# K and V projected for all node tiles before Q, and an expert block whose weights stand still while its rows move

### What does this kernel compute?

```python
x = x + gnn(layernorm(x), src, dst, edge_type_64, ...)   # 3125 nodes x 256, 50000 edges sorted by dst
x = x + ffn(layernorm(x), ...)                           # 16 experts, two per node, hidden 512
# gnn: enh = x + 0.1 * query_emb
Q, K, V = enh @ Wq + bq, enh @ Wk + bk, enh @ Wv + bv    # 4 heads x 64
scores = einsum(Q[dst], K[src] + 0.2 * rel_w[type]) / 8  # softmax over the edges of each dst
agg = segment_sum(softmax * V[src]); nodes without edges keep V
out = layernorm(msgs @ Wo + bo + x) * gamma + beta
# ffn, of each chosen expert e: gate * ((silu(x @ w1[e]) * (x @ w2[e])) @ w3[e])
```

### What does the change do?

In the first stage, K and V of all 25 tiles are projected, biased and stored; Q follows, in three groups of tiles (0 and 1, 2 to 7, 8 to 24) between which PE does its products for the edge tables. The rows of x are loaded into places of the ring that the first four quads' gathers don't use, by nine transfers for three, and `enhance` writes its result over them, where Q's products read them again. Q goes through four PSUM banks; DVE takes over POOL's two subtractions (`rest_of_q`, `low_piece`). The 26th tile is no longer projected. The marks (`breaks`) move to the end of DVE's first oct, and the links (`links`) to the end of its second.

In the expert stage DVE copies w1 and w2 of each block into one of two fixed buffers (`w_block`, 2048 columns fp32), and PE uses them as the stationary operand, 128 x 128 at a time, with the 128 turned rows moving. The hidden rows then come out already turned, so `turn_hid` and `copy_ht` go. DVE writes its product straight where w3's products read it. Rows have three buffers, gathered two blocks ahead, PE's loop has six blocks a turn for two, and PE reads its register for w3 ahead of each `second_half`. An expert without rows gets one block.

```diff
--- before.py
+++ after.py
...
-X_PARTS = ((0, 4), (4, 13), (13, 26))
+X_PARTS = ((0, 3), (3, 12), (12, 25))
+X_RUN = 3
 assert NODE_TILES % SLOT_TILES == 0
...
+        def x_tile(t):
+            lane, run, u = t // (4 * X_RUN), t % (4 * X_RUN) // X_RUN, t % X_RUN
+            return ring[:, lane, (STRIDE * run + 2 + u) * D:(STRIDE * run + 3 + u) * D]
...
+        xg = flat[:, WB * WX + 2 * HID:WB * WX + 2 * HID + XB * D].rearrange("p (b n) -> p b n", b=XB)
+        w_block = flat[:, WB * WX + 2 * HID + XB * D:WB * WX + 2 * HID + XB * D + 2 * 2 * KC * HID].rearrange("p (b n) -> p b n", b=2)
...
                 s_ev.wait(pool, t)
-                kv = kvq[:, t % NS, 0:2 * D]
...
             def gather_x(b):
-                f_tx.wait(pool, b - 2)
-                pool.indirect_dma_start(xg[:, b % 2, :], None, x3_table, bass.IndirectOffsetOnAxis(ap=slot_i[:, b:b + 1], axis=0)).then_inc(s_xg[b % 2], 16)
+                f_tx.wait(pool, b - XB)
...
+            def rest_of_q(t):
+                s_high.wait(v, t)
+                s_lo.wait(v, t - 3)
+                v.tensor_tensor(rest[:, t % 3, :], q_bank(t), q3[:, t, 0:D], ALU.subtract).then_inc(s_rest.sem, 1)
+
+            def low_piece(t):
+                s_mid.wait(v, t)
+                v.tensor_tensor(q3[:, t, 2 * D:3 * D], rest[:, t % 3, :], q3[:, t, D:2 * D], ALU.subtract).then_inc(s_lo.sem, 1)
+
+            def pieces_of_q(first, end):
+                for t in range(first, end):
+                    if t < NODE_TILES:
+                        rest_of_q(t)
+                    if t >= 1:
+                        low_piece(t - 1)
...
+            pieces_of_q(0, SEL_AT)
...
+            pieces_of_q(SEL_AT, DST_AT)
...
+            pieces_of_q(DST_AT, NODE_TILES + 1)
...
+                if o == 0:
+                    breaks()
+                if o == 1:
+                    links()
...
+            f_cw.open(v)
+
+
+            def copy_weights(b):
+                if b % COPIED == 0:
+                    experts[:] = weights_of(mybir.EngineType.DVE, b, COPIED)
+                e, w = experts[b % COPIED]
+                f_w.wait(v, e)
+                f_h.wait(v, b - 2)
+                v.tensor_copy(w_block[:, b % 2, :], w[:, 0:2 * KC * HID]).then_inc(f_cw.sem, 1)
+
+            experts = []
+            for b in range(2):
+                copy_weights(b)
             c(v.tensor_tensor(gates[:, :, 1], top[:, :, 1], top[:, :, 0], ALU.subtract))
             event("dl").set(v)
...
             def gated(b):
                 f_si.wait(v, b)
-                f_th.wait(v, b - 2)
-                v.tensor_tensor(hid[:, b % 2, :], act1[:, b % 2, :], bank[3 + b % 2][:, :], ALU.mult).then_inc(f_hid.sem, 1)
+                f_y.wait(v, b - 2)
+                v.tensor_tensor(hid_t[:, b % 2, :], act1[:, b % 2, :], bank[3 + b % 2][:, :], ALU.mult).then_inc(f_hid.sem, 1)
...
+                    copy_weights(b + 1)
                 gated(b)
...
-                act.activation(kvq[:, t % NS, 0:2 * D], bank[3 + 2 * b][:, :], ACT.Copy)
-                ins = act.activation(kvq[:, t % NS, 2 * D:3 * D], bank[2 + 2 * b][:, 0:D], ACT.Copy)
-                if t < NODE_TILES:
-                    ins = act.activation(q3[:, t, 0:D], bank[2 + 2 * b][:, 0:D], ACT.Copy)
-                ins.then_inc(s_ev.sem, 1)
+                act.activation(kvq[:, t % NS, :], bank[3 + 2 * (t % 2)][:, :], ACT.Copy).then_inc(s_ev.sem, 1)
+
+
+            def high_piece(t):
+                s_q.wait(act, t)
+                act.activation(q3[:, t, 0:D], q_bank(t), ACT.Copy).then_inc(s_high.sem, 1)
...
                 s_enh.wait(pe, t)
                 s_ev.wait(pe, t - 2)
                 for k in range(KC):
-                    pe.matmul(bank[3 + 2 * b][:, :], enh_t[:, b, k, :], w_qkv[:, k, 0:2 * D], start=(k == 0), stop=(k == KC - 1))
-                    pe.matmul(bank[2 + 2 * b][:, 0:D], enh_t[:, b, k, :], w_qkv[:, k, 2 * D:3 * D], start=(k == 0), stop=False)
-                if t == 0:
-                    event("bq").wait(pe)
-                pe.matmul(bank[2 + 2 * b][:, 0:D], ones_b[0:3, :], bq3[:, :], start=False, stop=True).then_inc(s_mm.sem, 1)
...
+            def project_q(t):
+                s_rest.wait(pe, t - 4)
+                for k in range(KC):
+                    pe.matmul(q_bank(t), x_tile(t)[:, k * P:(k + 1) * P], w_q[:, k, :], start=(k == 0), stop=False)
+                pe.matmul(q_bank(t), ones_b[0:3, :], bq3, start=False, stop=True).then_inc(s_q.sem, 1)
+
...
-            def first_half(b, i, e, w):
+            def first_half(b, i):
                 f_xt.wait(pe, b)
                 f_hid.wait(pe, b - 2)
-                f_w.wait(pe, e)
+                f_cw.wait(pe, b)
                 for m in range(2):
-                    for c in range(KC):
-                        at = (m * KC + c) * HID
-                        ins = pe.matmul(bank[1 + 2 * m + i][:, :], xg_t[:, i, c * P:(c + 1) * P], w[:, at:at + HID], start=(c == 0), stop=(c == KC - 1))
+                    for h in range(HC):
+                        for c in range(KC):
+                            at = (m * KC + c) * HID + h * P
+                            ins = pe.matmul(bank[1 + 2 * m + i][:, h * P:(h + 1) * P], w_block[:, i, at:at + P], xg_t[:, i, c * P:(c + 1) * P], start=(c == 0), stop=(c == KC - 1))
                 ins.then_inc(f_h.sem, 1)
 
...
+            def second_half(b, i):
+                ((_, w),) = weights_of(mybir.EngineType.PE, b, 1)
                 f_hid.wait(pe, b)
...
+            for b in (1, 2):
+                first_half(b, b % 2)
+                turn_x(b + 1, (b + 1) % XB, 16 * ((b + 1) // XB + 1))
+                second_half(b - 1, 1 - b % 2)
+            with pe.Fori(0, (BLOCKS - 4) // (2 * XB)) as it:
+                for k in range(2 * XB):
+                    b = it * (2 * XB) + 3 + k
+                    i = (3 + k) % 2
+                    first_half(b, i)
+                    turn_x(b + 1, (4 + k) % XB, it * 32 + 16 * ((4 + k) // XB + 1))
+                    second_half(b - 1, 1 - i)
+            first_half(BLOCKS - 1, 1)
+            second_half(BLOCKS - 2, 0)
```

249 lines of the change are left out of this document (116 added, 133 removed).

### What does the profiler show before the change?

The page is one execution under the profiler, slowest core; times in us unless marked ns, Lnnn a source line. Parts: engine busy times, 40 slices in busy tenths (PEclk is TensorE's granted clock), DMA queues, the critical chain, the costliest instruction groups (busy, mean ns, idle before and its releaser), DMA issues.

```text
span 1220.8 us, 21102 instructions
## 1 busy us (share of the span) xinstructions
PE 1015.0 (83%) x5697; PEld 694.2 (57%) x5698; DVE 814.4 (67%) x1671; ACT 702.6 (58%) x2450; POOL 787.9 (65%) x817
## 2 busy tenths in 40 slices
PE   5996567877887788778877789927999999999996
PEld 3553345655666566656665666714666665666663
DVE  6845798999999999999999979992211121211221
ACT  4765028988998898889888756742222222222221
POOL 3867777777777777777777376404565665666653
PEclk9998668999999999999999989658999999999998
DMA  6214888878888887878888710363535436544222
GB/s 202 78 70 131 288 257 268 256 249 250 279 252 259 256 271 251 263 252 266 256 260 250 254 36 21 133 227 91 144 49 145 95 52 193 151 99 94 49 43 26
DMA packets 115127, 215.54 MB, mean 177 GB/s; under 512 B 21291, under 2 KB 59227, under 8 KB 115035
## 3 DMA queue, kind: packets, MB, share of 16 engines
q0 software_dynamic: 49536, 132.19, 38.0%
q1 hardware_dynamic: 63835, 80.96, 20.6%
q10 hardware_dynamic: 1664, 1.31, 0.4%
HBM read 191.60 MB, written 22.80 MB: 176 GB/s over the span
## 4 chain that ended last, share of the span: by engine, by line
PE 41%; POOL 16%; DVE 15%; issue 14%; DMA 6%; ACT 5%; DVEq 1%; ACTq 0%; POOLq 0%; PEldq 0%
POOL ring L573 15%; PE qe_ps L1752 12%; PE bank L1767 8%; PE bank L1752 4%; DVE ring L812 4%; ACT wv L1343 3%; DMA ring<-kv_table,src_idx 3%; PE bank L1759 2%; DMA out<-y_st,slot_i 2%; PE qe_ps L1507 2%; DVE acc L824 2%; PE bank L1507 2%; DVE ring L806 2%; PE qe_ps L1672 1%; PE bank L1611 1%
## 5 line engine op out<-in xcount | busy, mean ns | idle before, releaser
L573 POOL DMA_INDIRECT ring<-kv_table,src_idx x440 | 423.2, 962 | 143.3 <-issue 128.4
L1343 ACT ACTIVATE wv<-ring,wgt 128x64 f32<-128x64 f32 x1628 | 406.2, 341 | 0.9 <-PE bank L1611 0.4
L1571 PE MATMUL qe_ps<-q,hot_t 128*128 x1320 | 206.8, 297 | 120.1 <-DVE ring L812 109.0
L1571 PEld LDWEIGHTS qe_ps<-q,hot_t 128*128 128x128 bf16 x1320 | 123.0, 104 | 180.0 <-issue 155.6
L1752 PE MATMUL qe_ps<-ring,xg_t 128*128 x384 | 177.8, 599 | 2.6 <-DVEq L97 2.6
L627 POOL DMA_INDIRECT out<-y_st,slot_i x64 | 104.1, 1627 | 114.6 <-DVE y_st L1153 65.7
L1611 PE MATMUL bank<-wv,hotf 128*128 128x260 f32 x588 | 161.1, 402 | 6.9 <-DVE acc L824 6.9
L806 DVE TENSOR_TENSOR ring<-ring,bank 128x1024 f32<-128x1024 f32 x110 | 133.3, 1212 | 23.2 <-DMA ring<-kv_table,src_idx 22.8
L812 DVE TENSOR_TENSOR ring<-ring,qe_ps 128x512 f32<-128x512 f32 x220 | 148.2, 676 | 0.2
L1465 ACT ACTIVATE act<-qe_ps 128x512 f32<-128x512 f32 x64 | 38.2, 597 | 183.9 <-PE qe_ps L1752 93.0
L818 DVE TENSOR_REDUCE score<-ring 128x16 f32<-128x1024 f32 x110 | 133.2, 1211 | 0.3
(11 more groups left out here) (325 smaller groups left out, 1605.4 us busy)
## 6 DMA issues: line engine op xcount, KB each, us to landing
ring<-in_w SPq DMA_DIRECT2D x48, 512.0 KB, 4.8
d_row<-d_rows SPq DMA_DIRECT2D x55, 256.0 KB
t_row<-t_rows SPq DMA_DIRECT2D x55, 256.0 KB
ring<-kv_table,src_idx POOLq DMA_INDIRECT x440, 4.3
kv_table<-ring SPq DMA_DIRECT2D x26, 256.0 KB, 2.0
out<-acc SPq DMA_DIRECT2D x26, 128.0 KB, 1.7
x_table<-ring SPq DMA_DIRECT2D x26, 128.0 KB, 1.9
ring<-kv_table SPq DMA_DIRECT2D x6, 512.0 KB, 8.4
```

The lines of the kernel that those rows point to most:

```text
L573: pool.indirect_dma_start(ring[:, u, place(g) * D:(place(g) + 2) * D], None, kv_table, bass.IndirectOffsetOnAxis(ap=src_idx[:, 4 * g + u:4 ...
L1343: ins = act.activation(wv[:, g % WV_N, u, h, 0:HD], v_rows(g)[:, u, h * HD:(h + 1) * HD], ACT.Copy, scale=w[:, col:col + 1])
L1571: ins = pe.matmul(q_ps[p % AHEAD][:, u * D:(u + 1) * D], hot_t[:, p // 4 % HB_N, hot_cols(p, u)], tile_of(q3, q_tiles[p % 4])[:, k * D:(k ...
```

### How long did it take before?

| what | us |
|---|---|
| median of 3 runs (1218.95 to 1223.07) | 1219.22 |
| the profiled execution, its own time | 1222.51 |
| its span, first to last instruction | 1220.8 |
| PE busy | 1015.0 |
| DVE busy | 814.4 |
| POOL busy | 787.9 |
| ACT busy | 702.6 |

### What happened to the run time?

The kernel now needs 1.1% less time.

The changed kernel takes **1206.3 us** (median of four runs, 1205.2 to 1209.2) against 1220.0 (four runs, 1219.0 to 1223.1): a ratio of 0.9887 with a 95% interval of 0.9861 to 0.9914, 13.7 us less. 1195.7 was forecast, with 1186 to 1211 as the range. The profiled execution took 1205.16 with a span of 1203.4, the one of before 1222.51 with 1220.8: these two lie 17.4 apart, since one is the shortest of its kernel's runs and the other is 2.5 above its kernel's median. What follows is read between these two spans first.

A forecast was written before the change was run, and what follows sets the result against it. PE was taken to bound the expert stage, POOL's gathers, nearly level with DVE, the edge stage. Expert stage -22.2 (-24.5 + 3.3 - 1.0) and first and edge stage -1.3 give -23.5 from 1219.2: 1195.7 us, range 1186 to 1211.

The forecast's parts named there:

- rival (b): Expert blocks: POOL can't issue while DVE copies, needs 5.63 us a block and becomes the bound; 10.5 longer, 1206; chance 0.10.
- the record: Expert block's first_half: each trace entry of 128 columns takes 0.11 us, 32 make 3.52, giving a period of 5.46.
- the upper bound of the edge stage: First and edge stage with every wait in line, DVE starting the edge stage at 122: +1.7 us instead of -1.3.
- What has to stay hidden for this: Expert block: DVE's copy (2.5 to 3.1 of 5.46 us), POOL's work (4.4) and PE's register load (0.82 at most) stay hidden.
- rival (a): Expert blocks: weight loads are not hidden under 128 columns; at 0.13 us each the period is 6.10, time 1235; chance 0.08.
- (c): Expert blocks: PE's register load comes out from under the products, +0.6 us in each period, 6.07, time 1233; chance 0.05.
- No more waits for rows: Expert blocks: PE's rare waits for gathered rows, 2.2 us in all, vanish because rows are gathered two blocks ahead.
- The start and the second block: Expert stage's start: register reads and two copies ahead of the first product, +3.3 us; second block starts sooner, -1.0.
- The end: Expert stage's end: as before, the last scatter waiting 2.88 us for the one before to land; no change.
- First and edge stage: Stages ahead of the experts: ninth quad's gathers at 152.2 instead of 153.5, POOL as before from there; -1.3 us.
- S: When DVE starts the edge stage: 119 us, where it did at 123.07; 115 to 122 as bounds.
- rival (d): Edge stage: the gathers' lead of 9.1 us lasts, DVE losing no extra time to marks and links; 1188; chance 0.09.

The follow-up runs named there:

- e3: The changed kernel, registers loaded from low halves of the same integers, with the copy of w1 and w2 on ScalarE instead of VectorE: 1195.7 us, ratio 0.9793.
- e12: The changed kernel, registers loaded from low halves, with each VectorE copy of 2048 columns made in four pieces of 512: 1202.6 us, ratio 0.9858.
- e5: The changed kernel, registers loaded from low halves, with every copy of w1 and w2 made twice in a row on VectorE: 1226.8 us, ratio 1.0049.
- e7: The changed kernel, registers loaded from low halves, with VectorE's copy replaced by a two-operand maximum of equal operands: 1226.3 us, ratio 1.0059.
- the control: The changed kernel with only the registers for a block's expert and buffer loaded from the low halves of the same integers: 1205.7 us, ratio 0.9875.
- e9: The kernel with the copies on ScalarE, with two row buffers instead of three: 1208.8 us, ratio 0.9900.
- e1: Only the change's hunks for the first stage, marks and links, expert blocks as before except registers loaded from low halves: 1217.4 us, ratio 0.9972.
- e10: The kernel with the copies on ScalarE, with marks and links computed ahead of the first edge quad again: 1202.9 us, ratio 0.9869.

### Why was the prediction right and where it was not?

The direction held and 1206.3 lies in the range, but in the case that I gave 0.10, not in the likeliest one. That it lies 0.3 us from rival (b)'s 1206 is luck. Between the profiles the hold costs 5.0 us where (b) has 10.5, the record 3.4 where it has nothing, the first half gives 2.9 more than forecast; and the medians lie 13.7 apart where the profiles lie 17.4. The range has a slip, too: 0.116 a record and the upper bound of the edge stage together give 1211, and I wrote 1208.

**The copy beside POOL's issues: the step that failed.** "What has to stay hidden for this" put POOL at 4.4 of 5.46 and let the copy run beside it. Rival (b) had the mechanism, and 1206. Its price was reached in another way than by 5.63 in every block: an issue is lengthened only when a copy falls beside it, 0.6 us a block on the average, and PE waits mostly where expert loads delay the scatters' landings as well. Taking the copy off VectorE (e3), cutting it (e12), doubling it (e5) and lengthening it (e7) move the time the way this says. Between the profiles of the control and e3 lie 10.0 us. Of these 7.0 are the hold, in the 62 periods, 1.4 of them the half clock behind the longest wait. Another 3.3 lie between first gather and first product, where DVE's first two copies and its load of registers stand ahead of the gates; that is the start that was forecast, not the hold.

**The evidence that I read wrongly** was the earlier trace rows. I compared medians, and the rows also show a longest gather of 1276 ns with a minimum of 940. That one is the first gather, and the first is long in the changed kernel too (1.25), so it proves nothing by itself; the sorting does. By what VectorE does meanwhile (changed kernel, 410 gathers between 118 and 655 us): 145 beside nothing but instructions with an operand in PSUM, none over 0.96 us; 94 beside the reduction of 1024 columns in SBUF (L857), with or without such a one, none over 0.95; 171 beside other instructions within SBUF, the one-hots above all, 30 of them over 1.03 and up to 1.23. Sorted in the same way, 24 of 168 are over 1.03 in the kernel before, up to 1.24, and none of the other 251 over 0.95. So the hold was there before the change, in short instructions.

The Trainium skill, "SBUF — State Buffer", Who interferes with whom, says of this: a copy in its fast two-port form keeps GpSimd out for its whole length, an instruction with two SBUF inputs contends only with a GpSimd instruction that reads SBUF, and one with a single SBUF input outside the fast forms, or a reduction, not at all. The trace agrees on the copy, on the reduction (94 gathers) and on instructions with an operand in PSUM (145). On two SBUF inputs it agrees that they hold an issue, which reads its offsets from SBUF, and e7 shows this at the issue's beginning alone. But the page also infers that such an instruction leaves the making of descriptors free and so doesn't stall a transfer; here it lengthened the issue from 0.95 to 2.79 us, and the measurement decides. The forecast named the page's rule and set it aside on short instructions.

**The record of 128 columns: right in kind, 1.5% too small.** 0.1116 us, 16 records in 1.79, for 0.11; with it the period is 5.515 and not 5.46, 3.4 us over 62. No load of weights shows, so rival (a) falls; `second_half` follows `turn_x` without a gap in 57 of 62 periods, so (c) as put, a load that shows in each period, falls too. In three of the others (1022.7, 1034.3, 1093.5) the load does show: the rows came in time for `turn_x` and too late for the load behind it, 1.3 us over the three. The Trainium skill, "TensorE: Matmul & The Clock Gate", Wait — 56ns, not 53.3ns?, has 56 ns for 128 columns at 2.4 GHz; an estimate by it, two such passes in a record, is 0.112, and the trace agrees.

**No more waits for rows: wrong as put, right once the copy is away.** With three buffers and ScalarE's copy there is none in 62 periods (e3), with two the long periods hold 14 us (e9).

**The start and the second block** came as written, +3.2 and -0.9 for +3.3 and -1.0. **The end** is 0.3 later: the last two blocks' results come 1.8 us apart, and the last scatter waits for the one before.

**First and edge stage: the place right, the size off.** S was to be 119 and is 119.8, POOL was to stand until 124 and stands until 125.3, and the 33rd gather at 152.2 is at 152.1; rival (d) falls. That the last agrees so well is in part luck: the marks took 3.5 us for 5.2, while S, the links and the quads behind the marks were each later or longer, by 0.2 to 0.8 us. And "From there POOL runs as before" was not so: from 153.9 - 152.1 = 1.8 at the ninth quad the gain grows to 3.7 at 620 us and 4.2 at the stage's end in this pair of profiles, and e1's timing gives 3.4. Between 300 and 540 us, window of the changed kernel (columns as in the earlier trace rows):

```profile
300.00:540.00 240.00, 196.91 (x1535) 154.13 (x1535) 236.98 (x444) 214.61 (x871) 182.12 (x189) 0.92 0.84 263
```

DVE is busy 237 of 240 us and POOL 182, so DVE and not POOL carries the stage there, and the times of POOL's gathers are the wrong measure for it. From its first added relation on, DVE's waits for rows fell from 18.2 us to 7.4 (22.8 before, less the 4.65 ahead of that relation), 10.8 less, while 3.5 of marks and 6.8 of links came in, 10.3 more; its start is 3.2 earlier: 3.7 in all, of the 4.2 seen. The same sum holds for e10 against the kernel with ScalarE's copy: start 11.3 later, 10.3 less work behind it, waits of 8.5 for 4.6, so 4.9 later, and its first expert gather is 4.9 later (821.68 for 816.74). The term should have been read on DVE, as its start and its waits.

Three things stay open. What the first half is worth to better than e1's 2.0 to 4.8. Why loads of experts between 996 and 1057 us delay landings into PE's path more than the earlier ones; they come closest to each other there, six in 60 us, but no run spaced them apart. And why a quarter of the excess (e12) leaves most of the long periods.

### What carries over to other kernels?

Before giving an idle VectorE work within SBUF, ask whether GpSimd issues indirect transfers at that time, and sort GpSimd's durations by what VectorE runs beside them: the maxima and not the medians tell. A copy that nobody waits for in the loop cost 7 of 1206 us there, and moving it to an engine on which it takes half as long again was the best version. A lead in buffers hides an engine's late fits only on the path that has it: with five row buffers the rows were early, and PE waited for the copy behind the gates instead. When a wait has to vanish, look at which wait ended last afterwards. A late operand can cost more than its own delay: here a register's load came out from behind it, and TensorE's clock fell to half behind the long waits.

### What did the runs show that I had not expected?

- In the changed kernel a gather that begins while the copy runs ends 0.81 to 0.86 us after it, a scatter 1.47 to 1.52, nearly their whole lengths of 0.95, 0.99 and 1.63; the copy takes 1.25 us on the average and 1.46 at most, for 1.22.
- A two-operand operation within SBUF (2.28 us) holds issues that begin beside it, and not those that have begun; a copy holds both; a reduction from SBUF holds neither.
- Pieces of 512 columns cut the excess from 36 to 9 us though they follow each other closely: GpSimd gets in between.
- ScalarE copies 2048 fp32 columns in 1.91 us, VectorE in 1.22.
- DVE's load of eight registers takes 0.60 us from whole integers (changed kernel, 16 loads) and 1.8 to 2.4 from the low halves of the same integers (control, 16 loads), with nothing else altered between the two.
